# A decoder block of scan, cross attention and experts: the decays' subtraction on another engine, context work at the start, and a new program order

### Which function is being tuned?

```python
def scan(hidden):                       # sublayer 1, chunk by chunk in the reference
    zxbcdt = bitlinear(rmsnorm(hidden), in_proj_w)      # z 256, xBC 512, dt 4 heads
    xBC = silu(causal_conv(xBC, 4 taps))                # x 256, B 128, C 128
    dt = softplus(dt + dt_bias);  a = -exp(A_log) * dt
    cs = cumsum(a)                                      # per head, over the tokens
    y[l] = sum over s <= l of (C[l] . B[s]) * exp(cs[l] - cs[s]) * dt[s] * x[s]
    y = rmsnorm((y + x * Dp) * silu(z))
    return hidden + bitlinear(y, out_proj_w)
def xattn(x, ctx):                      # sublayer 2, ctx has 77 rows per sequence
    char2sub = softmax(Q(x) K(ctx)) V(ctx)              # tokens look at the context
    sub2char = interp(softmax(Q(ctx) K(x)) V(x), 128)   # context rows look at tokens
    g = sigmoid(Wg [char2sub, sub2char] + bg)
    return g * char2sub + (1 - g) * sub2char
def ffn(x):                             # sublayer 3: 8 experts of 64, 2 per token, 1 shared
    return sum(gate_e * (gelu(x W1_e + b1_e) W2_e + b2_e)) + gelu(x Ws1 + bs1) Ws2 + bs2
x = layernorm(x + scan(x)); x = layernorm(x + xattn(x, ctx)); x = layernorm(x + ffn(x))
```

### What was edited?

`segments(n)` moves from GpSimd's list to VectorE's, the same operations unchanged. Keys, values and their buffers hold all quads and groups at once; keys and values alternate between banks 6 and 7 and wait for no later attention. The context is loaded in two halves, with the attention weights before it. Space for this comes from buffers that share memory with the experts' hidden layer; the experts' selection table is loaded into that space as a load of its own, before the hidden layer is written. All four compute engines get a new order of blocks, and TensorE's list has 21 filler matmuls (bf16, 512 columns, result unused) where it had 1.

```diff
         def load_x / load order of SyncE
+            def load_ctx(i):
+                sp.dma_start(ctx_s[:, 2 * i * TQ:2 * (i + 1) * TQ], ctxT[:, 2 * i * TQ:2 * (i + 1) * TQ]).then_inc(ctx_in[i], 16)
             load_x(0)
             sp.dma_start(W[:, 0:W_OUT], ...)
+            sp.dma_start(W[:, W_ATT:W_FFN], ...)
+            load_ctx(0)
             sp.dma_start(wtap[:, :, :] ...)
             load_x(1)
-            sp.dma_start(W[:, W_ATT:W_FFN], ...)
             sp.dma_start(W[:, W_OUT:W_ATT], ...)
-            sp.dma_start(ctx_s[:, :], ctxT[:, :]).then_inc(ctx_in, 16)
+            load_ctx(1)
             load_x(2)
...
         GpSimd
-            def segments(n):
-                q, at = n // FB, n % FB * NH
-                reach(pool, y_psum, n // GB - 1)
-                reach(pool, sums_landed[n // GB % 2], 16 * (q + 1))
-                for h in range(NH):
-                    ins = pool.tensor_scalar(decay[:, n % (2 * GB), h, :], sums_in[:, q % 2, at + h, :],
-                                             sums_all[:, q, at + h:at + h + 1], 0.0, ALU.subtract, ALU.min)
-                ins.then_inc(seg_ready, 1)
...
         VectorE
+            def segments(n):
+                q, at = n // FB, n % FB * NH
+                reach(dve, y_psum, n // GB - 1)
+                reach(dve, sums_landed[n // GB % 2], 16 * (q + 1))
+                for h in range(NH):
+                    ins = dve.tensor_scalar(decay[:, n % (2 * GB), h, :], sums_in[:, q % 2, at + h, :],
+                                            sums_all[:, q, at + h:at + h + 1], 0.0, ALU.subtract, ALU.min)
+                ins.then_inc(seg_ready, 1)
...
         ScalarE
             def keys1(q):
-                reach(act, s1_psum, 2 * (q - 1))
                 reach(act, p1_psum, q + 1)
-                act.activation(p1[:, q % 2, :], bank[7][:, 0:TQ], ...
+                act.activation(p1[:, q, :], bank[6][:, 0:TQ], ...
             def keys2(q):
-                reach(act, s2_psum, 2 * (q - 1))
...
             def values(g):
-                reach(act, o_psum, GB * (g - 3))
                 reach(act, vvs_psum, g + 1)
-                act.activation(vvs[:, bass.ds(g % 4 * GB, GB), :], bank[7][0:LS, :]...
+                act.activation(vvs[:, group(g), :], bank[6 + g % 2][0:LS, :]...
...
         TensorE
             def keys1(q):
                 if q == 0:
-                    pe.wait_ge(ctx_in, 16)
-                    pe.wait_ge(wout_ready, 1)
                     pe.wait_ge(copies_ready, 1)
-                reach(pe, dif_part, FB * q - GB if q else 0)
-                reach(pe, vvs_ready, 2 * q)
+                    pe.wait_ge(attw_ready, 1)
+                if q % 2 == 0:
+                    pe.wait_ge(ctx_in[q // 2], 16)
+                reach(pe, vvs_ready, 2 * q - 1)
...
             def spread_x1(g):
-                reach(pe, vvs_ready, min(NG, g + 2))
+                reach(pe, vvs_ready, NG)
...
-            weight_sum_in(0); transpose_q(0); weight_sum_out(0); project_bc(0); project_dt(0); attention_weights(0)
-            decay_sums(0); convolve_x(0); gram(0); transpose_q(1); project_z(0); project_bc(1); project_dt(1)
-            convolve_x(1); scan_out(0); scan_out(1); keys1(0); keys2(0); filler(); decay_sums(1); gram(1)
+            weight_sum_in(0); attention_weights(0); transpose_q(0); filler(); project_bc(0); keys1(0)
+            project_dt(0); filler(); values(0); weight_sum_out(0); keys2(0); decay_sums(0); values(1)
+            convolve_x(0); transpose_q(1); keys1(1); keys2(1); gram(0); values(2); project_bc(1); project_z(0)
+            project_dt(1); values(3); keys1(2); scan_out(0); scan_out(1); convolve_x(1); keys2(2); values(4)
+            gram(1); decay_sums(1); project_z(1); project_bc(2); transpose_y(0); values(5); keys1(3)
+            project_out(0); convolve_x(2); transpose_x1(0); scan_out(2); keys2(3); transpose_q(2); scan_out(3)
+            values(6); project_dt(2); first_scores(0); second_scores(0); values(7); decay_sums(2); project_z(2)
...
```

More of the change, by code:

```diff
@@ L131, in build @@
         magic_bias = sb("magic_bias", [128, 1])
+        hid = sb("hid", [128, 2, NE, FT])
+        hid_s = sb("hid_s", [96, 2, FT])
+        fill_space = hid[:, 0].rearrange("p e n -> p (e n)")
+        low, low_out, sel_in = fill_space[:, 0:772], fill_space[:, 772:772 + DI], fill_space[:, 1028:1028 + (NE + 1) * 128]
         win_q = sb("win_q", [128, 772])
@@ L218, in build @@
         ctx_s = sb("ctx_s", [128, NB * LS])
-        p1 = sb("p1", [128, 2, TQ])
-        p2 = sb("p2", [128, 2, TQ])
+        p1 = sb("p1", [128, NQ, TQ])
+        p2 = sb("p2", [128, NQ, TQ])
         shift2 = sb("shift2", [LS, NB])
-        vvs = sb("vvs", [LS, 2 * FB, 256])
+        vvs = sb("vvs", [LS, NB, 256])
         nmx1 = sb("nmx1", [128, GB])
@@ L488, in _ @@
[L488 to L492, removed]
@@ new lines, in _ @@
+            skip_x(2); skip_x(3); input_rms(2); weighted_x(2); weighted_x(3); scaled_input(3); first_rstd(0)
+            input_rms(3); weighted_x(4); weigh_y(1); biased_x1(0); y_rms(1); skip_x(4); attention_residual(0)
+            weighted_x(5); skip_x(5); first_rstd(1); second_rstd(0); weigh_y(2); expert_residual(0); biased_x1(1)
+            y_rms(2); weighted_x(6); skip_x(6); weighted_x(7); skip_x(7); first_rstd(2); attention_residual(1)
+            second_rstd(1); weigh_y(3); skip_x(8); biased_x1(2); weighted_x(8); y_rms(3); skip_x(9); weighted_x(9)
@@ new lines, in _ @@
+            attention_residual(2); expert_residual(1); first_rstd(3); second_rstd(2); weigh_y(4); y_rms(4)
+            expert_residual(2); weighted_x(10); skip_x(10); skip_x(11); biased_x1(3); weighted_x(11)
+            attention_residual(3); first_rstd(4); second_rstd(3); weighted_x(12); weigh_y(5); biased_x1(4)
+            weighted_x(13); expert_residual(3); y_rms(5); skip_x(12); skip_x(13); attention_residual(4)
+            second_rstd(4); first_rstd(5); weigh_y(6); expert_residual(4); biased_x1(5); y_rms(6); weighted_x(14)
@@ L756, in _ @@
[L756 to L764, removed]
-            first_exps(2); values(3); second_exps(2); softplus_log(3); evacuate_bc(5); evacuate_w2(2); first_tap(5)
@@ L766, in _ @@
-            evacuate_e1(2); evacuate_xw(2); silu_z(4); mixed(4); mixed(5); sums_evacuate(3); y_quantise(3)
-            silu_bc(5); y_evacuate(3); keys1(2); decays(10); keys2(2); x2_evacuate(2); x1_evacuate(3); y_square(4)
-            second_exps(3); values(4); decays(11); evacuate_bc(6); first_exps(3); first_tap(6); y_quantise(4)
-            evacuate_w2(3); silu_x(5); y_evacuate(4); evacuate_e1(3); evacuate_xw(3); silu_bc(6); silu_z(5)
-            mixed(6); mixed(7); silu_x(6); x1_evacuate(4); x2_evacuate(3); decays(12); first_exps(4); y_square(5)
@@ L771, in _ @@
-            scores(0); second_exps(4); silu_z(6); evacuate_w2(4); values(5); evacuate_e1(4); evacuate_xw(4)
-            y_quantise(5); evacuate_bc(7); mixed(8); mixed(9); y_evacuate(5); decays(13); decays(14); first_tap(7)
-            keys1(3); x2_evacuate(4); decays(15); x1_evacuate(5); keys2(3); first_exps(5); second_exps(5)
-            silu_bc(7); values(6); silu_x(7); evacuate_w2(5); evacuate_e1(5); y_square(6); evacuate_xw(5)
-            mixed(10); mixed(11); y_quantise(6); y_evacuate(6); silu_z(7); hidden(0); x2_evacuate(5); hidden(1)
@@ L776, in _ @@
-            x1_evacuate(6); scores(1); y_square(7); second_exps(6); first_exps(6); gate_rows(0); hidden(2)
-            y_quantise(7); hidden(3); values(7); evacuate_w2(6); y_evacuate(7); evacuate_e1(6); evacuate_xw(6)
-            hidden(4); mixed(12); hidden(5); mixed(13); gate_rows(1); x1_evacuate(7); hidden(6); hidden(7)
-            x2_evacuate(6); hidden(8); scores(2); first_exps(7); second_exps(7); hidden(9); evacuate_w2(7)
-            evacuate_e1(7); hidden(10); gate_rows(2); evacuate_xw(7); hidden(11); mixed(14); mixed(15); hidden(12)
@@ L781, in _ @@
-            hidden(13); x2_evacuate(7); hidden(14); hidden(15); scores(3); gate_rows(3); hidden(16); hidden(17)
-            hidden(18); hidden(19); hidden(20); gate_rows(4); hidden(21); hidden(22); hidden(23); hidden(24)
+            mean_square(0); scan_rates(0); weight_sum_in(0); quantise(0); mean_square(1); evacuate_q(0)
+            weight_sum_out(0); value_weights(0); evacuate_bc(0); keys1(0); softplus_log(0); values(0); keys2(0)
+            sums_evacuate(0); first_tap(0); values(1); quantise(1); silu_bc(0); keys1(1); silu_x(0); evacuate_q(1)
@@ new lines, in _ @@
+            keys2(1); decays(0); first_tap(1); values(2); decays(1); evacuate_bc(1); silu_z(0); softplus_log(1)
+            values(3); keys1(2); decays(2); y_square(0); silu_bc(1); silu_x(1); mean_square(2); sums_evacuate(1)
+            y_quantise(0); keys2(2); silu_z(1); values(4); y_evacuate(0); evacuate_bc(2); first_tap(2); decays(3)
+            values(5); quantise(2); x1_evacuate(0); keys1(3); mean_square(3); evacuate_q(2); silu_x(2); values(6)
```

(122 more changed lines are left out.)

155 lines of the change are left out of this document (39 added, 116 removed).

### What did one profiled run look like?

How to read it: one execution, slowest core, us unless ns; L and a number is a source line. 1 busy time by engine, 2 the same in 40 slices (tenths; PEclk the granted TensorE clock), 3 DMA queues, 4 the chain that set the end, 5 groups by cost and what they waited for, 6 DMA issues and landing times.

```text
span 257.1 us, 4414 instructions
## 1 busy us (share of the span) xinstructions
PE 207.0 (81%) x1180; PEld 167.9 (65%) x1180; DVE 195.1 (76%) x680; ACT 168.5 (66%) x420; POOL 151.1 (59%) x252
## 2 busy tenths in 40 slices
PE   0199993789388998878686887869979799999991
PEld 0187883569275887767575775649846487787781
DVE  0669858398497789889688759757888888988973
ACT  2764747777659877388938729946667775946650
POOL 3366499849986449693756699961556424034021
PEclk9999997569859799997999999996599799999997
DMA  6940500040002200000310000000000000010111
GB/s 179 406 192 1 166 4 0 0 163 4 1 0 84 84 1 0 1 1 3 124 43 1 1 0 0 3 0 0 1 1 4 0 0 4 0 42 1 42 42 41
DMA packets 5454, 10.54 MB, mean 41 GB/s; under 512 B 499, under 2 KB 2998, under 8 KB 5430
## 3 DMA queue, kind: packets, MB, share of 16 engines
q1 hardware_dynamic: 4848, 9.34, 10.3%
q10 hardware_dynamic: 582, 0.93, 1.0%
HBM read 9.19 MB, written 1.08 MB: 40 GB/s over the span
## 4 chain that ended last, share of the span: by engine, by line
PE 35%; POOL 22%; DVE 15%; ACT 13%; issue 11%; DMA 2%; POOLq 1%; DVEq 0%; ACTq 0%
POOL decay L412 13%; PE bank L1464 4%; PE bank L1302 3%; ACT L523 3%; PE bank L1490 3%; PE bank L1362 2%; PE bank L1285 2%; PE bank L1275 2%; DVE stats L848 2%; DMA x_all<-x 2%; PE bank L1261 1%; DVE acc L916 1%; PE bank L1398 1%; PE bank L1406 1%; PE bank L1475 1%
## 5 line engine op out<-in xcount | busy, mean ns | idle before, releaser
L412 POOL TENSOR_SCALAR decay<-sums_in,sums_all 128x128 f32<-128x128 f32 x64 | 49.7, 792 | 0.0
L523 ACT ACT_TABLE_LOAD x27 | 34.6, 1283 | 0.5
L1275 PE MATMUL bank<-wtap,qsT 128*128 128x256 f32 x128 | 30.3, 392 | 0.0
L1275 PEld LDWEIGHTS bank<-wtap,qsT 128*128 128x128 f32 x128 | 25.4, 199 | 3.7
L382 POOL TENSOR_TENSOR rstd<-mv,eps 128x2 f32<-128x2 f32 (+1 forms) x13 | 3.0, 231 | 35.3 <-DVE mv L851 35.3
L916 DVE SCALAR_TENSOR_TENSOR acc<-xs,W,acc 128x256 f32<-128x256 f32 x48 | 23.0, 528 | 0.7 <-ACT xs L581 0.4
L1464 PE MATMUL bank<-x2T,W 128*128 128x512 f32 (+1 forms) x50 | 21.8, 532 | 0.2
L1302 PEld LDWEIGHTS bank<-u_dt,decay 128*128 128x128 f32 x128 | 17.2, 209 | 5.2 <-DVE mv L851 3.4
L1302 PE MATMUL bank<-u_dt,decay 128*128 128x64 f32 x128 | 17.9, 290 | 3.2 <-DVE mv L851 1.6
L440 POOL TENSOR_TENSOR y_w<-y,R 128x512 f32<-128x512 f32 x8 | 10.3, 1285 | 14.7 <-DVE y L950 14.7
L383 POOL TENSOR_TENSOR rstd<-rstd,neg_half 128x2 f32<-128x2 f32 (+1 forms) x21 | 16.2, 772 | 1.7
(11 more groups left out here) (244 smaller groups left out, 614.4 us busy)
## 6 DMA issues: line engine op xcount, KB each, us to landing
sums_in<-sums_rows SPq DMA_DIRECT2D x8, 512.0 KB, 4.5
x_all<-x SPq DMA_DIRECT2D x4, 256.0 KB, 6.8
out<-y_out SPq DMA_DIRECT2D x3, 256.0 KB, 2.3
W<-wpack SPq DMA_DIRECT2D x1, 646.5 KB, 6.5
W<-wpack SPq DMA_DIRECT2D x1, 643.0 KB, 10.0
ctx_s<-ctxT SPq DMA_DIRECT2D x1, 616.0 KB, 10.7
wtap<-tpack SPq DMA_DIRECT2D x1, 512.0 KB, 7.1
W<-wpack SPq DMA_DIRECT2D x1, 396.0 KB, 5.8
```

The costliest lines, as they stand in the source:

```text
L412: ins = pool.tensor_scalar(decay[:, n % (2 * GB), h, :], sums_in[:, q % 2, at + h, :], sums_all[:, q, at + h:at + h + 1], 0.0, ALU.subtrac ...
L523: act.preload_act_table_set(sets[0])
L1275: ins = pe.matmul(bank[1][:, j * DI:(j + 1) * DI], qsT[:, g % 4 * GB + j, k:k + L], wtap[:, k, :], start=False, stop=j == GB - 1 and k == ...
```

### What were the times without the change?

| | |
|---|---|
| time, median of 3 (lowest, highest) | 259.66 us (258.5, 260.86) |
| profiled execution: its own time; span | 259.14 us; 257.1 us |
| TensorE matmuls: busy, share, count | 207.0 us, 81%, 1180 |
| TensorE weight loads | 167.9 us, 65%, 1180 |
| VectorE | 195.1 us, 76%, 680 |
| ScalarE | 168.5 us, 66%, 420 |
| GpSimd | 151.1 us, 59%, 252 |
| bytes read from and written to memory | 9.19 MB, 1.08 MB |
| mean granted TensorE clock | 0.914 of full speed |

### Faster or slower?

The kernel after takes 244.77 us (median of 4 runs, 240.81 to 246.61), the kernel before 259.98 us (median of 4, 258.50 to 260.86). The profiled execution took 244.01 us, its span is 242.1 us, and the mean granted TensorE clock is 0.953 (0.914 before).

A forecast was written before the change was run, and what follows sets the result against it. No single engine was taken to set the span (TensorE fullest at 81%, VectorE 76%); work passes between engines in program order. 21 - 4 - 3 - 5 = 9 us gained, to about 250 us, between 238 and 261.

The forecast's parts named there:

- Direction and main term: Faster by over 1%, chance 0.72; GpSimd's decay subtractions, 34.2 us on the chain of waits, become at most 13.1 us on VectorE.
- The ceiling of 21 us: The most the subtraction's move to VectorE could save on the chain: 34.2 us shrinking to at most 13.1 us.
- VectorE's cost: VectorE takes over 64 subtractions at 303 ns, gaining about 19.4 us, from about 195 to 214 us busy.
- The 5 us set aside for new waits in VectorE's queue: VectorE's queue, holding decays as well as norms, turns perhaps a quarter of the ceiling, 5 us, into new waits.
- Keys and values out of the groups: Value matrices, 5.9 us of the chain, leave the middle for the head, before the first convolution; counted as nothing.
- The head: Before the first scan: attention weights, keys and values placed ahead delay it by an estimated 3 us.
- Table loads: ScalarE loads its tables 33 times instead of 27, six at 1283 ns, 7.7 us; half charged, 4 us.
- The slower outcome, 266 us: VectorE's 19.4 us whole on the chain, plus 7.7 and 3 us; only 24 of 34.2 us return; slower, chance 0.15.

### Why was the prediction right, and where its steps missed?

The main cause is the move of the decays' subtraction off GpSimd, and it works through GpSimd's queue. With the subtraction put back on GpSimd and all else of the change kept, the kernel took 262.6 us, a ratio to the kernel before of 1.0075 (1.0018 to 1.0133), so nothing of the gain was left. With the subtraction alone moved in the old kernel it took 248.7 us, 0.957 (0.951 to 0.964), where the whole change has 0.933 (0.920 to 0.946): about two thirds of the gain. With the subtraction on VectorE, but as many useless ones added on GpSimd at the same places, it took 261.0 us. The forecast was 250 us, 238 to 261, and faster. It came to 244.8. That the sum came so near is in part luck, as its terms missed in both directions.

- **Direction and main term: borne out, by another path.** The prediction counted the subtraction's 34.2 us on the chain and shrank them to 13.1 by the ratio of the two durations, as if the decays' own lateness were the cost. The added useless subtractions refute that reading for the new lists: the decays came at VectorE's speed, 288 ns each, the first scan output was done no later (43.9 us against 44.4), and the loss was whole. What the chain booked as subtraction was the wait of the small operations behind it in GpSimd's one list: the scan's weighting (`y_w`) began 5.4 us after its input in the kernel before, and the added work held the first weighting for 2.7 us and one residual factor for 2.9 us after their inputs were ready. VectorE's other work took about 3 us more beside the added subtractions, so a small part of that loss may be contention between the two engines; the runs do not separate it. The ceiling of 21 us is near what the move is worth inside the new order, 262.6 - 244.8 = 17.8 us by the medians; in the old lists it is 11.6.
- **VectorE's cost.** The estimate was 64 at 303 ns, 19.4 us; it is 16.1 us at 317 ns (durations overlap a little, so the busy time is less than 64 x 317 ns). Its other work is also shorter, 203.6 - 16.1 = 187.5 us where it was 195.1. Of the 13.1 us that the prediction left for the subtraction on the chain, 2.1% of the span, 5.1 us, is there. The 5 us set aside for new waits in VectorE's queue cannot be read off by themselves, but VectorE did become a limit: its share of the chain went from 15% to 24%, 38.6 to 58.1 us, and to 37% with the subtraction alone moved in the old lists.
- **Keys and values out of the groups, counted as nothing: probably wrong.** With the subtraction moved in the old kernel the groups take 145.6 us from the first attention end to the last; with the full change 135.0. Those 10.6 us come from early context, order and fillers together, which cost 6.8 us more in the head. With the context put back late the ratio was 0.956 (0.946 to 0.967), against 0.933 (0.920 to 0.946) for the full change, so some 6 us hang on it, at the edge of the noise. How much the order alone gives was not run, and the fillers' part (247.3 us without them) is not separated from noise.
- **The head: mis-sized.** It was charged 3 us for the context work in front of the first scan. With the move alone the first group's attention ends at 76.8 us, with the full change at 83.6: the rest costs 6.8 us there. That is just what the move gains in the head (83.9 to 76.8, 7.1 us), which is why the head of the two kernels looks alike.
- **Table loads: mis-sized.** Six more were forecast and half their time charged, 4 us; there are seven more, 9.0 us of ScalarE, and yet ScalarE's share of the chain fell from 13% to 6%.
- **The slower outcome, 266 us, did not come**, since it needed VectorE's added time to lie whole on the chain.
- **The clock, which the sum left out.** The mean granted clock rose from 0.914 to 0.953. The added fillers are not the main reason: without any of them it is 0.937; with the subtraction alone moved, and one filler as before, 0.948; with it back on GpSimd and all 21 fillers in place, 0.879. What set it stays open: TensorE's matmuls left 45.8 us of the span idle at 0.948 and 45.7 us at 0.879. It may carry a part of the gain, as the same list of TensorE was busy for 216.3 us with the subtraction back on GpSimd and for 200.7 us after. But on the chain TensorE's part did not fall between these two (47% of 261.9 us, 123 us, and 54% of 242.1 us, 131 us), while GpSimd's fell from 20% to 3%, 52 to 7 us.

On the choice of the engine, the Trainium skill, GPSIMD Engine Reference, section 4.1 Engine selection, calls one-input elementwise work on GpSimd roughly line-rate, against about twice slower for two inputs. Here the one-input subtraction of 128x128 with a clamp takes 792 ns on GpSimd in the kernel before and 317 ns on VectorE in the kernel after, 2.5 times; the measurement decides.

### What carries over to other kernels?

When a chain of waits puts a large share on one operation of an engine that works in order, ask what stands behind it in that engine's list: the share may be the queue's and not the operation's. Adding the same load with an unused result, at the same places, tells the two apart. A reordering or an early preparation can be worth nothing, or less, until the limit is lifted: the rest of this change alone gave a ratio of 1.0075, and once the queue was free it took the ratio from 0.957, for the move by itself, to 0.933, some 6 us more.

### What did the runs show of the hardware that was not expected?

VectorE's subtraction is not always 280 ns. In the kernel after its 64 have this spread (ns, least/median/most):

```profile
L928 DVE TENSOR_SCALAR decay<-sums_in,sums_all x64: 275/280/1299, 33.4 to 157.7; 128x128 f32<-128x128 f32 x64
```

At least the first block of four ran slowly while GpSimd worked beside it, 2.73 us for what takes 0.87 us elsewhere (the kernel after, VectorE and GpSimd):

```profile
33.44 2.73 DVE L928 TENSOR_SCALAR decay<-sums_in,sums_all 128x128 f32<-128x128 f32 x4 [2.18 <-DMA sums_in<-sums_rows]
33.68 1.19 POOL L426 TENSOR_TENSOR x_d<-x_tok,R 128x256 f32<-128x256 f32 x2
34.82 1.26 POOL L393 TENSOR_TENSOR u<-x_all,R 128x512 f32<-128x512 f32 x1
```

With the useless subtractions added on GpSimd, the same first block came at 30.93 us, while GpSimd stood idle, and took 0.88 us. Yet a GpSimd at work is not enough: later in that run eight of VectorE's subtractions took 1.73 us in the middle of GpSimd's, against 1.65 us in the kernel after. Slower beside a busy GpSimd was VectorE's accumulation `acc`, which reads two tensors, six operations each (first the run with the added work, GpSimd busy with it and with the kernel's own products; then the kernel after, GpSimd idle):

```profile
38.40 4.04 DVE L920 SCALAR_TENSOR_TENSOR acc<-xs,W,acc 128x256 f32<-128x256 f32 x6
```

```profile
40.58 2.46 DVE L907 SCALAR_TENSOR_TENSOR acc<-xs,W,acc 128x256 f32<-128x256 f32 x6
```

The Trainium skill, GPSIMD Engine Reference, section 8 Key points, says that GpSimd shares its SBUF interfaces with VectorE and that they contend where VectorE's instruction has two SBUF inputs or runs in a 2-port perf mode. The accumulation, 4.04 against 2.46 us, agrees with it; which mode the subtraction runs in no run here shows. This contention is a small part of the outcome: with 52 us of useless work added on GpSimd, VectorE was busy for only 1.1 us longer in all, about 3 us in its work other than the decays.
